# Bias by a one-row product, token numbers from the rows, and another order on VectorE in a tiled expert layer

### Which function is being tuned?

```python
idx = jnp.argmax(gates, axis=1)
scores = jnp.take_along_axis(gates, idx[:, None], axis=1)
h = jax.nn.gelu(jnp.einsum('td,edf->etf', x, w1) + b1[:, None, :], approximate=False)
y = jnp.einsum('etf,efd->etd', h, w2) + b2[:, None, :]
out = jnp.take_along_axis(y, idx[None, :, None], axis=0)[0]
out = out * scores
...
x = x + _L1_ffn_ref(_layernorm(x, axis=-1), ...)
```

### What was edited?

TensorE opens each tile's second group of products with a product of a row of ones (one partition) and the tile's bias row, so that the bias is in the accumulated sum; VectorE's separate addition and its buffer go. Column 0 after the values now holds the gate weight and column 1 the token number in its integer form, which the store reads straight from the loaded row; VectorE's cast goes, and a row buffer is loaded anew once its store has landed rather than once its sum is made. In VectorE's step the normalisation now stands ahead of the loading of the expert's number and the weights' copy. The weights' buffer is free once the second products are done.

```diff
         def sorted_rows(j, p):
             if alive(j - XR, TILES):
-                sp.wait_ge(rj_done, j - XR + 1)
+                sp.wait_ge(stored[p % 2], 8 * (j - XR - p % 2) + 16)
...
-        nc.gpsimd.memset(empty_row[:, D:D + 1], float(NO_TOKEN)).then_inc(empty_set, 1)
+        nc.gpsimd.memset(ones_row[:], 1.0)
+        nc.gpsimd.memset(empty_row[:, D:D + 1], float(NO_TOKEN))
+        nc.gpsimd.memset(empty_row[:, D + 1:D + 2].bitcast(U32), NO_TOKEN).then_inc(empty_set, 1)
...
-        nc.gpsimd.tensor_copy(xw[:, :, D], token_no[:])
+        nc.gpsimd.tensor_copy(xw[:, :, D + 1].bitcast(U32), token_no[:])
...
             wait_apart(pool, (rj_done, j + 1))
-            nc.gpsimd.indirect_dma_start(out=out_rows, out_offset=bass.IndirectOffsetOnAxis(ap=token[:, p, :], axis=0),
-                                         in_=rj[:, p, :], in_offset=None, bounds_check=T - 1,
-                                         oob_is_err=False).then_inc(stored[p], 16)
+            nc.gpsimd.indirect_dma_start(out=out_rows, out_offset=bass.IndirectOffsetOnAxis(ap=xr[:, p, D + 1:D + 2].bitcast(U32), axis=0),
+                                         in_=rj[:, p % 2, :], in_offset=None, bounds_check=T - 1,
+                                         oob_is_err=False).then_inc(stored[p % 2], 16)
...
-        pipelined(pool, store, TILES, 0, 2, 2, 1)
+        pipelined(pool, store, TILES, 0, XR, XR, XR - 1)
...
-        nc.vector.reciprocal(xw[:, :, D + 1], rs[3]).then_inc(slots5_done, 1)
+        nc.vector.reciprocal(xw[:, :, D], rs[3]).then_inc(slots5_done, 1)
...
         def tile_step(j, p):
             if alive(j, TILES):
-                if alive(j - 4, TILES):
-                    dve.wait_ge(y_done, j - 3)
-                e = dve.value_load(tile_expert[0:1, bass.ds(j, 1)], min_val=0, max_val=E1 - 1)
-                nc.vector.tensor_copy(w_own[:, p % 4], w_all[:, bass.ds(e, 1), :].rearrange("p a w -> p (a w)")).then_inc(own_done, 1)
                 dve.wait_ge(xr_in[p], 16 // XR * (j - p) + 16)
                 if alive(j - 2, TILES):
                     dve.wait_ge(trj, j - 1)
                 nc.vector.tensor_scalar(hj[:, p % 2], xr[:, p, 0:D], xr[:, p, D + 3:D + 4], xr[:, p, D + 2:D + 3],
                                         ALU.mult, ALU.add).then_inc(hj_done, 1)
-            c, q, q2, r = j - 3, (p + 1) % 4, (p + 1) % 2, (p - 3) % XR
+                if alive(j - 4, TILES):
+                    dve.wait_ge(down5_mm, j - 3)
+                e = dve.value_load(tile_expert[0:1, bass.ds(j, 1)], min_val=0, max_val=E1 - 1)
+                nc.vector.tensor_copy(w_own[:, p % 4], w_all[:, bass.ds(e, 1), :].rearrange("p a w -> p (a w)")).then_inc(own_done, 1)
+            c, q2, r = j - 3, (p + 1) % 2, (p - 3) % XR
             if alive(c, TILES):
                 dve.wait_ge(down5_mm, c + 1)
-                nc.vector.tensor_tensor(yj[:, q2], bank[4 + q2][:, 0:D], w_own[:, q, 2 * I1 + I1 // P:W_ALL], ALU.add).then_inc(y_done, 1)
                 if alive(c - 2, TILES):
                     dve.wait_ge(stored[q2], 8 * (c - q2))
-                dve.wait_ge(y_done, c + 1)
-                nc.vector.tensor_copy(token[:, q2], xr[:, r, D:D + 1])
-                nc.vector.scalar_tensor_tensor(out=rj[:, q2], in0=yj[:, q2], scalar=xr[:, r, D + 1:D + 2],
+                nc.vector.scalar_tensor_tensor(out=rj[:, q2], in0=bank[4 + q2][:, 0:D], scalar=xr[:, r, D:D + 1],
                                                in1=xr[:, r, 0:D], op0=ALU.mult, op1=ALU.add).then_inc(rj_done, 1)
...
             c, q, q2 = j - 2, (p - 2) % 4, p % 2
             if alive(c, TILES):
+                if alive(c - 2, TILES):
+                    pe.wait_ge(rj_done, c - 1)
+                nc.tensor.matmul(bank[4 + q2][:, 0:D], ones_row[:], w_own[0:1, q, 2 * I1 + I1 // P:W_ALL], start=True, stop=False)
                 pe.wait_ge(gelu_done, c + 1)
-                if alive(c - 2, TILES):
-                    pe.wait_ge(y_done, c - 1)
                 for f in range(I1 // P):
                     last = nc.tensor.matmul(bank[4 + q2][:, 0:D], gj[:, q2, f, :], w_own[:, q, I1 + D * f:I1 + D * f + D],
-                                            start=(f == 0), stop=(f == I1 // P - 1))
+                                            start=False, stop=(f == I1 // P - 1))
                 last.then_inc(down5_mm, 1)
```

More of the change, by code:

```diff
@@ L197, in _build @@
     tile_expert = sb("tile_expert", [P, TILES], I32)
-    token = sb("token", [P, 2, 1], U32)
+    ones_row = sb("ones_row", [1, P])
     back_row = sb("back_row", [P, E0, CT, 1], U32)
@@ L314, in _build @@
     gj = carve([P, 2, I1 // P, P])
-    yj = carve([P, 2, D])
     rj = carve([P, 2, D])
@@ L454, in _build @@
     down5_mm = sem("down5_mm")
-    y_done = sem("y_done")
     rj_done = sem("rj_done")
```

### Where does the old version spend its time?

The page is one execution under the profiler, slowest core; times in us unless marked ns, Lnnn a source line. Parts: engine busy times, 40 slices in busy tenths (PEclk is TensorE's granted clock), DMA queues, the critical chain, the costliest instruction groups (busy, mean ns, idle before and its releaser), DMA issues.

```text
span 926.2 us, 18122 instructions
## 1 busy us (share of the span) xinstructions
PE 756.2 (82%) x5227; PEld 522.3 (56%) x5227; DVE 513.1 (55%) x2153; ACT 411.5 (44%) x1014; POOL 445.6 (48%) x792
## 2 busy tenths in 40 slices
PE   4787998999999999923689999999999960059994
PEld 4676655555657777722245666666565530058883
DVE  4877553333222323341778888899888524037773
ACT  2555332222222223212146887787786850036552
POOL 4411327777710243245245775776664333735453
PEclk8999799999999999975569999999999995569998
DMA  9990001111100323114653455555442051122110
GB/s 244 144 258 19 1 7 41 46 41 38 43 0 15 111 80 116 55 56 100 129 108 82 111 115 102 110 105 111 84 91 51 4 199 31 54 53 55 50 51 12
DMA packets 74921, 72.33 MB, mean 78 GB/s; under 512 B 8061, under 2 KB 65488, under 8 KB 72540
## 3 DMA queue, kind: packets, MB, share of 16 engines
q1 hardware_dynamic: 68428, 59.92, 29.6%
q0 software_dynamic: 5600, 11.12, 3.7%
q10 hardware_dynamic: 816, 0.39, 0.2%
HBM read 43.65 MB, written 27.33 MB: 77 GB/s over the span
## 4 chain that ended last, share of the span: by engine, by line
PE 67%; DVE 9%; issue 8%; DMA 5%; POOL 4%; ACT 3%; SPq 2%; DVEq 2%; ACTq 0%; POOLq 0%
PE bank L1575 10%; PE bank L1576 10%; PE bank L1721 7%; PE bank L1674 6%; PE bank L1598 6%; PE bank L1702 6%; PE bank L1627 4%; POOL sorted_rows L802 3%; DMA arena<-arena 3%; DVE rt L1118 2%; PE bank L1733 2%; PE bank L1705 2%; PE bank L1528 2%; SPq L566 2%; PE bank L1816 2%
## 5 line engine op out<-in xcount | busy, mean ns | idle before, releaser
L1118 DVE CUSTOM_DVE_ANT_0 rt<-bank,alibi 128x256 f32<-128x256 f32 x512 | 192.7, 421 | 47.9 <-PE bank L1674 41.1
L1045 DVE TENSOR_TENSOR arena<-arena,bank 128x512 f32<-128x512 f32 (+1 forms) x128 | 75.1, 587 | 187.5 <-ACT arena L1302 157.5
L1332 ACT ACTIVATE arena<-bank 128x512 f32<-128x512 f32 x256 | 151.8, 597 | 45.2 <-PE bank L1702 18.1
L1302 ACT ACTIVATE arena<-bank 128x512 f32<-128x512 f32 (+1 forms) x128 | 65.9, 517 | 209.1 <-PE bank L1576 182.6
L1575 PE MATMUL bank<-arena 128*128 128x320 f32 (+2 forms) x256 | 116.2, 535 | 6.2 <-DVE arena L1045 6.1
L1674 PE MATMUL bank<-arena 72*128 72x256 bf16 x512 | 105.5, 291 | 18.4 <-DMA arena<-qk_parts 9.1
L1576 PE MATMUL bank<-arena 128*128 128x320 f32 (+2 forms) x256 | 111.3, 516 | 0.3 <-issue 0.3
L1702 PE MATMUL bank<-arena 81*128 81x256 bf16 x512 | 104.8, 277 | 7.0 <-DMA arena<-arena 5.1
L785 POOL TENSOR_TENSOR arena<-arena 128x234 f32<-128x234 f32 (+2 forms) x192 | 83.8, 469 | 28.3 <-ACT arena L1332 28.1
L1674 PEld LDWEIGHTS bank<-arena 72*128 72x128 bf16 x512 | 39.1, 102 | 77.0 <-DVE arena L1118 33.0
L1721 PE MATMUL bank<-arena 128*32 128x256 f32 x1024 | 82.3, 395 | 0.1
(11 more groups left out here) (244 smaller groups left out, 1368.8 us busy)
## 6 DMA issues: line engine op xcount, KB each, us to landing
arena<-qk_parts SPq DMA_DIRECT2D x64, 192.0 KB
qk_parts<-arena SPq DMA_DIRECT2D x16, 384.0 KB, 2.8
back_rows<-empty_row SPq DMA_DIRECT2D x1, 4096.0 KB, 41.1
arena<-back_rows SPq DMA_DIRECT2D x16, 256.0 KB, 2.7
arena<-qk_parts SPq DMA_DIRECT2D x32, 128.0 KB
arena<-in_w SPq DMA_DIRECT2D x2, 2048.0 KB, 11.0
xg_rows<-empty_row SPq DMA_DIRECT2D x1, 2580.0 KB, 42.6
arena<-xg_rows SPq DMA_DIRECT2D x8, 322.5 KB, 4.2
```

Of the source, the lines that this page charges most:

```text
L1045: nc.vector.tensor_tensor(out, sil[:, k, 0:out.shape[1]], bank[4 + k][:, 0:out.shape[1]], ALU.mult).then_inc(hid_done, 1)
L1118: last = nc.vector.tensor_tensor_reduce(biased[n % 2 * QT + u], bank[n % 2][:, SEQ * u:SEQ * u + SEQ], alibi[:, h, P * (1 - u):P * (1 - u) ...
L1302: nc.scalar.activation(sil[:, k, 0:width], bank[2 + k][:, 0:width], ACT.Silu).then_inc(sil_done, 1)
L1332: nc.scalar.activation(prT3[:, n % PR].rearrange("p k t -> p (k t)"), bank[2 + n % 2][:], ACT.Exp).then_inc(exp3_done, 1)
```

### How long did it take before?

| | |
|---|---|
| median of 3 runs | 928.6 us (921.28 to 938.41) |
| profiled execution, its own time | 928.14 us |
| its span in the trace | 926.2 us |
| TensorE busy | 756.2 us (82%) |
| VectorE busy | 513.1 us (55%) |
| ScalarE busy | 411.5 us (44%) |
| GpSimd busy | 445.6 us (48%) |
| mean granted clock of TensorE, share of full speed | 0.913 |

### Faster or slower?

New time over old: 1.0073, so slower.

The changed kernel is slower by 0.7%. Its median is 940.4 us (929.0 to 953.6, 25 runs) beside 933.4 us (921.3 to 944.2, 25 runs) for the kernel before on the same chips; the ratio is 1.0073 with a 95% interval of 1.0042 to 1.0104, so 4 to 10 us more.

A forecast was written before the change was run, and what follows sets the result against it. VectorE was taken to set the 2.33 us tile, then TensorE at 2.10 + 0.23 = 2.33 us. About +1 us at halved clock less 0.6 at the tail gave +0.4, perhaps 0.5 more waits: 929.5 us, range 921 to 938.

The forecast's parts named there:

- VectorE stops being the limit: Last experts' stage: losing bias and cast (0.44 us), VectorE falls below 2.0 us per tile and no longer sets the pace.
- The price of the added product: TensorE, each tile: one fp32 product of 128 columns adds 0.23 us, a row of one partition streaming no faster.
- TensorE's own work: Last experts' stage: the pace less TensorE's waits, 2.33 - 0.23 = 2.10 us per tile.
- The product eats the idle time: TensorE, each tile: the added product fills the 0.23 us of waits, so the pace stays 2.33 us.
- The halved clock at the start: Stage's start: two or three tiles pay 0.43 us for the added product at halved clock, about +1 us.
- Bias, cast and the step between them dropping out of the tail: After the last product: these three steps no longer run, which takes 0.6 us off the end.
- The way to the other side: TensorE's waits stay as latencies, 39 tiles each pay 0.23 us, 9 us, 937 us; slower by over 2% given 0.03.

### Why was the prediction wrong?

The forecast was about one microsecond more and no real change, 929.5 us; the kernel became 0.7% slower, beyond its interval, and the median of 940.4 us lies above the range of 921 to 938. Of the 10.9 us between the two, 4.8 are the base: the forecast started from 928.6 us, a median of three runs, where 25 runs gave 933.4. The rest is the change itself, which was 7 us and not 1.

The main cause is the shape of the bias product: a product of one row among products of 128 rows costs TensorE 0.61 us per tile (0.41 for itself and 0.20 more in the four products behind it), where the forecast priced it at 0.23. With the same product made of 128 rows the tile fell from 2.50 to 2.12 us, and the stage, from the landing of the first tile's rows to the end of the span, from 113.5 to 99.7 us. In the kernel before they were 2.33 and 107.1 us.

- VectorE stops being the limit: right. Before the change its rows added up to 2.39 us per tile; after it, it waited 20.0 of 70 us for TensorE, and TensorE waited for nothing.
- The price of the added product: this is the step that failed. Four ordinary products take 0.89 to 0.91 us, one 0.22 to 0.23, and the forecast expected a row of one partition to be no faster, but did not ask whether it could be slower. It is as fast as any other when it follows one of its own kind: issued twice in a row, the second took 0.22 us. What is dear is the change between the two shapes, 0.19 us on the way in and 0.20 on the way out, 0.39 us in each of 39 tiles, or 15 us; the two stages differ by 13.8. With the bias product made of 64 rows the tile took 2.51 us, as with one row, and with 96 rows 2.11 us, as with 128. The Trainium skill, TensorEngine Tiling (Array Packing), Key Properties, says that changing the tiling mode drains TensorE, and under Available Configurations lists row tilings of 128, 64 and 32 rows. The 2.51 us with 64 rows and the 2.11 us with 96 rows fit a change of mode at 64 rows and none at 96.
- TensorE's own work, taken as the pace less its waits, 2.33 - 0.23 = 2.10 us: too high, a second term that was mis-sized. With the bias left out a tile took 1.89 us wherever TensorE didn't wait. The rows of a tile that had to wait hold more than work. In the kernel before, the chain of waits shows such a tile, which waited for its normalisation (start us, us, what): first the transpose (L1808), then the two groups of four products:

```profile
854.14 0.33 PE bank L1808
854.47 0.90 PE bank L1816 x8
855.37 0.89 PE bank L1825 x8
```

  That is 2.12 us of rows against 1.89 of work, and the transpose makes nearly all of the difference: in the changed kernel, whose TensorE never waits, it adds 0.11 us, as most of its record lies under the product ahead of it. In some tiles the group behind the transpose is longer too, 1.05 us against 0.89:

```profile
857.10 0.33 PE bank L1808
857.42 1.05 PE bank L1816 x8
```

  Part of the cost of starting again after a wait is booked as busy. The two errors had opposite signs: 0.21 us too much for the work, 0.38 too little for the product. That they cancel in part is luck. Their difference, 0.17 us in each of 39 tiles, is 6.6 us, against 6.4 us of measured stage.
- "The product eats the idle time": it eats far more. The true idle time was 2.33 - 1.89 = 0.44 us per tile, and the one-row product took 0.61. A product of 128 rows, at 0.22 us, eats less than that: with it the stage was 7.4 us shorter than before the change.
- The halved clock at the start, about +1 us: it was +0.41 us to the end of the first tile's last product. No bias product ran at half clock in the changed kernel: the granted clock was 0.52 from 813 to 819.5 us, and 1.00 when the first of them began.
- Bias, cast and the step between them dropping out of the tail, 0.6 us: from the last product to the end of the span it is 0.61 us less, but the agreement is partly luck. In the last tile before the change 0.64 us lie between the start of the bias addition and the start of the last sum, and 0.28 of them are a wait for an earlier store to land. And the chain that ends last leaves TensorE before the last tile in both kernels (at 910.5 us before, at 913.6 after) and ends through GpSimd's stores, so that the three steps themselves shortened the span is not shown.
- The way to the other side, that every tile pays 0.23 us and the time is 937 us, came nearer to the result, but its reason isn't what happened: TensorE's waits did vanish from every tile.

The rest of the change is a gain: with the bias back on VectorE, and the token numbers and VectorE's order as changed, the stage takes 98.6 us against 107.1, and the kernel 925.2 us against 932.9 (ratio 0.993, 0.989 to 0.997). Which of these two parts brings it was not tried.

That TensorE empties itself between the two shapes is what the Trainium skill, TensorEngine Tiling (Array Packing), Key Properties, says of a change of tiling mode; that the two shapes are two such modes is inferred from the runs. The trace shows a trait that fits: behind products of 128 rows the weight load of the one-row product starts at the same moment as the product (both at 857.07 us), and so does the first load of the group behind it (both at 857.48 us), while the 128-row bias product and its group start 0.11 us behind their loads (861.20 and 861.31 us, 861.43 and 861.54 us). Just ahead of these two groups of loads the weight loads (PEld) stand idle in the changed kernel, 3.4 us in 28 tiles or 0.12 us each (830 to 900 us; busy us, mean ns, idle before):

```profile
L1823 PEld LDWEIGHTS bank<-arena 128*128 128x128 f32 x224 | 27.1, 191 | 3.4
L1820 PEld LDWEIGHTS bank<-arena,ones_row 1*128 1x128 f32 x56 | 8.2, 182 | 3.4
```

With the bias product made of 128 rows they don't:

```profile
L1823 PEld LDWEIGHTS bank<-arena 128*128 128x128 f32 x252 | 30.9, 193 | 0.0
L1820 PEld LDWEIGHTS bank<-arena,ones_row 128*128 128x128 f32 x64 | 10.0, 196 | 0.0
```

No run here looked inside the engine, so the emptying is argued; that the cost lies in the change of shape, and its size, is shown.

### What carries over to other kernels?

Before a small product is slipped into a stream of full ones, to add a bias for instance, look at its row count: with 1 row and with 64 rows it cost 0.39 us here beyond its 0.22, at every place where it stands alone. The same sum with 96 or 128 rows (the constant divided by their number) costs only the product; zeros below the first row were not tried. Where one small product is needed, a second one like it directly behind it cost only 0.22 us. And moving the bias to TensorE brought nothing even at the better shape: with the bias on VectorE the stage took 98.6 us and the kernel 925.2, with it in a product of 128 rows 99.7 and 927.8. Last, the busy time of an engine that waits is no measure of its work: take the work from a stretch or a tile in which it doesn't wait.

### What did the runs show of the hardware?

- An fp32 product with 1 or 64 rows between products of 128 rows costs 0.41 us in place of 0.22, and the first group of 128-row products behind it 1.09 in place of 0.89; a second one-row product costs 0.22; with 96 rows nothing is lost. All at a granted clock of 1.00.
- At a granted clock of 0.50, in one tile of the kernel with two one-row products, they took 0.72 and 0.43 us and the group behind them 2.00 in place of 1.71.
- TensorE's pieces of the chain after a wait are longer than in an unbroken stream: 0.33 us for a transpose that adds 0.11 to an unbroken chain, and in some tiles 1.05 for a group that takes 0.89.
